# A recommendation tower: a ninth one-hot table, rows dealt to partitions in blocks, and the steps interleaved

### What is the reference?

```python
e = jnp.stack([tbl_0[ids[:, 0]], ..., tbl_25[ids[:, 25]]], axis=1)      # (2048, 26, 128)
combined = jnp.concatenate([dense[:, None, :], e], axis=1)              # (2048, 27, 128)
inter = jnp.einsum('bnd,bmd->bnm', combined, combined)[:, TRIU_I, TRIU_J]
h = jnp.concatenate([dense, inter, dense], axis=1)                      # (2048, 607)
h = jnp.maximum(h @ W_top1 + b_top1, 0.0)                               # 512
h = jnp.maximum(h @ W_top2 + b_top2, 0.0)                               # 256
y = h @ W_top3
```

### What does the change do?

- Nine tables are one-hot (the ninth has 1250 rows), 17 are gathered: 76 chunks of one-hot rows a step instead of 66, 18 transposed slots a side instead of 19.
- A table's row r lies in partition r // chunks instead of r % 125, so that a partition loads one contiguous block.
- One-hot matrices go through one ring of ten units of two chunks, each with its own signal, instead of three buffers of a whole table.
- The loop's step holds the Gram products and the layers of step i with transposes and one-hot products of step i + 1 between them; side 1's transposes end the step, side 0's stand ahead of layer 1.
- ScalarE makes all copies from the transposes' banks. Pairs have one buffer a side. Indices are loaded in two parts. The result is stored step by step.
- At the start, two staging places lie in side 1's row buffer, so side 1's first gathers wait for the split of six tables.

The core of the diff (TensorE's and DVE's order, the ring, the table's layout):

```diff
-    OH = 3
+RING = 10
+PAIR = 2
-            return (hot[h].rearrange("(c p) d -> p c d", p=R), h % TABLE_PLACES,
+            return (hot[h].rearrange("(p c) d -> p c d", p=R), place,
...
+                for u in units_of(h):
+                    pe.wait_ge(onehot_ready, f * U + (u + 1))
+                    for n in range(PAIR):
+                        c = UNITS[u][1] + n
+                        for x in range(2):
+                            last = nc.tensor.matmul(o, table[h][x][0:R, c, :], onehot[0:R, u % RING, n, :],
+                                                    start=c == x == 0, stop=c == CH[h] - 1 and x == 1)
+                    last.then_inc(onehot_used, 1)
...
-                for side in range(SIDES):
-                    for q in range(len(GROUPS)):
-                        transpose_group(i, side, q)
-                for side in range(SIDES):
-                    products(i, side)
-                for side in range(SIDES):
-                    transpose_pairs(i, side)
-                for m in range(M1):
-                    layer1(i, m)
-                if not last:
-                    hot_rows(i, 0)
-                for m in range(M2):
-                    layer2(i, m)
-                if not last:
-                    hot_rows(i, 1)
-                layer3(i)
-                if not last:
-                    for m in range(2, len(LOTS)):
-                        hot_rows(i, m)
+                f = i + 1
+                products(i, 0)
+                products(i, 1)
+                if more:
+                    hot_table(f, 0)
+                transpose_pairs(i, 0)
+                if more:
+                    hot_table(f, 1)
+                transpose_pairs(i, 1)
+                if more:
+                    transpose_groups(f, 0, (0, 1))
+                    hot_tables(f, (2, 3))
+                    transpose_groups(f, 0, range(2, len(GROUPS)))
+                layer1(i)
+                if more:
+                    hot_tables(f, (4, 5))
+                layer2(i)
+                if more:
+                    hot_table(f, 6)
+                layer3(i)
+                if more:
+                    hot_tables(f, range(7, LOTS[-1][0]))
+                    transpose_groups(f, 1, (0, 1))
+                    hot_tables(f, LOTS[-1])
+                    transpose_groups(f, 1, range(2, len(GROUPS)))
...
+            first, second = units_through(1), units_through(5)
...
+                if more:
+                    onehots(f, range(0, first))
                 triangle(i, 0)
-                for side in range(SIDES):
-                    dense_parts_of(i, side)
                 triangle(i, 1)
+                if more:
+                    onehots(f, range(first, first + 2))
+                pairs_low(i, 0)
+                if more:
+                    onehots(f, range(first + 2, first + 4))
+                pairs_low(i, 1)
+                if more:
+                    onehots(f, range(first + 4, second))
                 split_hidden1(i)
+                if more:
+                    dense_parts_of(f, 0)
+                    onehots(f, range(second, U))
+                    dense_parts_of(f, 1)
...
-N_HOT = 8
+N_HOT = 9
```

More of the change, by code:

```diff
@@ L64, in dlrm_tower, with units_of, units_through @@
     CH = [t.shape[0] // R for t in hot]
-    assert all(t.shape[0] % R == 0 for t in hot)
-    AHEAD = 2
-    OH = 3
-    PER_VISIT = 512 // SB
-    OH_CHUNKS = [max(CH[o::OH]) for o in range(OH)]
-    LOTS = [range(h, min(h + PER_VISIT, HOT)) for h in range(0, HOT, PER_VISIT)]
-    NT = 3
[L76 to L79, removed]
+    assert all(t.shape[0] % R == 0 and c % PAIR == 0 for t, c in zip(hot, CH))
+    PER_LOT = 512 // SB
+    LOTS = [range(h, min(h + PER_LOT, HOT)) for h in range(0, HOT, PER_LOT)]
+    UNITS = [(h, c) for h in range(HOT) for c in range(0, CH[h], PAIR)]
+    U = len(UNITS)
+    IDS_EARLY = 4
+    def units_of(h):
+        return [u for u, unit in enumerate(UNITS) if unit[0] == h]
+    def units_through(h):
+        return units_of(h)[-1] + 1
+    NT = 3
+    LATE = range(3, len(LOTS) - 1)
+    VISITS = [("hot", 0, 0), ("T", 0, 0), ("T", 0, 1), ("hot", 0, 1)] \
+        + [("T", 0, q) for q in range(2, len(GROUPS))] + [("hot", 0, 2)] + [("hot", 0, m) for m in LATE] \
+        + [("T", 1, 0), ("T", 1, 1), ("hot", 0, len(LOTS) - 1)] + [("T", 1, q) for q in range(2, len(GROUPS))]
+    assert sorted(VISITS) == sorted([("T", s, q) for s in range(SIDES) for q in range(len(GROUPS))]
+                                    + [("hot", 0, m) for m in range(len(LOTS))])
+    BANK = [n % NT for n in range(len(VISITS))]
     per_step = [BANK.count(k) for k in range(NT)]
-    before_loop = [BANK[-len(LOTS):].count(k) for k in range(NT)]
+    transposed = [sum(1 for v, b in zip(VISITS, BANK) if v[0] == "T" and b == k) for k in range(NT)]
     def visit(i, what, side, q):
@@ L93, in filled @@
         k = BANK[n]
-        return k, i * BANK[:SIDES * len(GROUPS)].count(k) + BANK[:n + 1].count(k)
-    def on_scalar(side, q):
-        return (q + side) % 2 == 0
+        return k, i * transposed[k] + sum(1 for v, b in zip(VISITS[:n + 1], BANK) if v[0] == "T" and b == k)
     ctx = ExitStack()
@@ L121, in dlrm_tower @@
         ident = sb("ident", [P, P])
-        row_no_int = sb("row_no_int", [P, max(CH)], int32)
-        row_no = sb("row_no", [P, max(CH)])
+        sizes = sorted(set(CH))
+        row_no_int = [sb(f"row_no_int{n}", [P, n], int32) for n in sizes]
+        row_no = [sb(f"row_no{n}", [P, n]) for n in sizes]
         ids_wide = sb("ids_wide", [P, HOT, SB], int32)
-        onehot = [sb(f"onehot{o}", [P, OH_CHUNKS[o], SB], fp32r) for o in range(OH)]
+        onehot = sb("onehot", [P, RING, PAIR, SB], fp32r)
         table = [[sb(f"table{h}_{x}", [P, CH[h], D], fp32r) for x in ("high", "low")] for h in range(HOT)]
@@ L132, in dlrm_tower @@
         b2s = sb("b2s", [P, M2])
[L135 to L141, removed]
+        stage = sb("stage", [P, max(max(CH) * D, 2 * H1, SIDES * PLACES + SB)])
+        pairs = [stage[:, s * PLACES:(s + 1) * PLACES] for s in range(SIDES)]
+        y_row = stage[0:1, SIDES * PLACES:SIDES * PLACES + SB]
+        rows_flat = rows[1][:, :, :].rearrange("p n d -> p (n d)")
+        A, B_, SCRATCH, STAGE, HID2 = range(5)
+        places = [rows_flat[:, 0:8 * D], rows_flat[:, 8 * D:16 * D], scratch[:, :], stage[:, :],
+                  hid2[:, :, :].rearrange("p m b -> p (m b)")]
+        PLACE_OF = [A, B_, SCRATCH, STAGE, A, B_, SCRATCH] + [STAGE] * (HOT - 7)
+        IN_ROWS = 6
         bankT = [pb(f"bankT{k}") for k in range(NT)]
@@ L202, in dlrm_tower @@
         SPLITS = [tables_part(h) for h in range(HOT)] + [
[L203 to L207, removed]
+            weights_part(w_pairs[:, 0:half, :], SCRATCH, [wp[x][:, 0:half, :] for x in range(2)], H1),
+            weights_part(w_pairs[:, half:C, :], HID2, [wp[x][:, half:C, :] for x in range(2)], H1),
+            weights_part(w2, SCRATCH, [w2s[x][:, :, :] for x in range(2)], H2),
+            weights_part(w_dense, STAGE, [wd[x][:, :] for x in range(2)], H1)]
         WHOLES = len(SPLITS)
@@ L257, in _ @@
             load_whole(1)
+            load_ids(0, (IDS_EARLY, HOT), ids_late_loaded)
             sp.dma_start(idx[:, 1:TILES, :], cold_ids[:, 1:TILES, :]).then_inc(idx_loaded, 16)
             load_dense(0, 0)
-            load_dense(0, 1)
-            for n in range(2, WHOLES):
+            load_whole(2)
+            load_whole(3)
+            for n in range(4, WHOLES):
                 load_whole(n)
-            for dst, src in ((w3s[:, :], w3), (b1s[:, :], b1), (b2s[:, :], b2)):
-                sp.dma_start(dst, src).then_inc(small_loaded, 16)
@@ L265, in _ @@
-            with sp.Fori(0, STEPS - 1) as i:
-                for side in range(SIDES):
[L268 to L276, removed]
+                if n == IN_ROWS:
+                    for dst, src in ((w3s[:, :], w3), (b1s[:, :], b1), (b2s[:, :], b2)):
+                        sp.dma_start(dst, src).then_inc(small_loaded, 16)
+                    sp.wait_ge(split_ready, IN_ROWS)
+                    load_dense(0, 1)
@@ L278, in _ @@
+            refill(0)
+            refill_late(0)
+            with sp.Fori(1, STEPS - 1) as f:
+                refill(f)
+                store(f - 1)
+                refill_late(f)
+            store(STEPS - 2)
+            store(STEPS - 1)
+            sp.wait_ge(y_stored, STEPS * 16 + 16)
         @block.gpsimd
@@ L293, in gather_group @@
                         ).then_inc(rows_loaded[side][q], 16)
-            for i in range(STEPS):
+            for f in range(STEPS):
                 for side in range(SIDES):
-                    if i == 0 and side == 0:
+                    if f == 0 and side == 0:
                         pool.wait_ge(first_idx_loaded, 16)
-                    elif i == 0 and side == 1:
+                    elif f == 0 and side == 1:
                         pool.wait_ge(idx_loaded, 16)
```

(171 more changed lines are left out.)

131 lines of the change are left out of this document (70 added, 61 removed).

### What does the profiler show before the change?

How to read it: one execution, slowest core, us unless ns; L and a number is a source line. 1 busy time by engine, 2 the same in 40 slices (tenths; PEclk the granted TensorE clock), 3 DMA queues, 4 the chain that set the end, 5 groups by cost and what they waited for, 6 DMA issues and landing times.

```text
span 470.4 us, 14167 instructions
## 1 busy us (share of the span) xinstructions
PE 345.7 (73%) x6112; PEld 311.7 (66%) x6112; DVE 286.3 (61%) x808; ACT 123.3 (26%) x189; POOL 275.4 (59%) x295
## 2 busy tenths in 40 slices
PE   0306447235998699869986998699869985998466
PEld 0206346234996599659965997499749974997465
DVE  2137466125955598469845984599459955985221
ACT  1012136100225022502250225023501360126002
POOL 6727603777306777677767775777677757771000
PEclk9999677855999799979998899889988999899659
DMA  3954560442103722361124223921262229210000
GB/s 97 106 141 137 133 214 25 80 124 54 28 2 68 123 55 55 64 128 53 50 61 118 67 56 57 118 70 50 62 99 85 56 57 107 82 50 17 4 3 1
DMA packets 29461, 34.79 MB, mean 74 GB/s; under 512 B 5705, under 2 KB 24323, under 8 KB 29443
## 3 DMA queue, kind: packets, MB, share of 16 engines
q1 hardware_dynamic: 20228, 15.66, 20.0%
q0 software_dynamic: 9216, 18.89, 14.4%
HBM read 34.52 MB, written 0.01 MB: 73 GB/s over the span
## 4 chain that ended last, share of the span: by engine, by line
PE 62%; DMA 12%; DVE 9%; issue 8%; ACT 7%; SPq 2%; ACTq 0%; DVEq 0%
PE bankT L321 24%; DMA stages<-in_tbl 9%; PE bankH L365 7%; PE bankH L351 6%; PE bankH L366 6%; PE gram L351 6%; PE bankH L367 6%; ACT featT L439 4%; PE bankT L337 4%; DMA square<-in_tbl 3%; PE bankZ L360 3%; DVE featT L439 2%; DVE square L563 2%; DVE pairsT_low L577 2%; PE bankH L397 2%
## 5 line engine op out<-in xcount | busy, mean ns | idle before, releaser
L290 POOL DMA_INDIRECT rows<-in_tbl,idx x288 | 274.6, 954 | 149.3 <-issue 85.0
L544 DVE TENSOR_SCALAR onehot<-ids_wide,row_no 125x256 fp32r<-125x256 int32 x528 | 162.7, 383 | 29.3 <-DMA ids_wide<-in_hot_ids 22.2
L321 PE MATMUL bankT<-onehot,table_high 125*128 125x256 f32 x528 | 136.7, 297 | 48.0 <-DVE table_low L530 44.9
L321 PEld LDWEIGHTS bankT<-onehot,table_high 125*128 125x128 f32 x528 | 106.4, 202 | 52.7 <-DVE table_low L530 32.7
L321 PE MATMUL bankT<-onehot,table_low 125*128 125x256 f32 x528 | 134.7, 293 | 0.0
L321 PEld LDWEIGHTS bankT<-onehot,table_low 125*128 125x128 f32 x528 | 106.7, 202 | 0.0
L439 DVE COPY featT<-bankT 128x512 f32<-128x512 f32 (+1 forms) x40 | 44.6, 1133 | 40.1 <-PE bankT L337 39.5
L461 ACT COPY featT<-bankT 128x256 f32<-128x256 f32 x64 | 38.2, 715 | 88.6 <-PE bankT L321 88.6
L337 PE MATMUL bankT<-ident,rows 128*128 128x128 f32 x304 | 45.5, 286 | 12.4 <-ACT featT L461 3.3
L337 PEld LDWEIGHTS bankT<-ident,rows 128*128 128x128 f32 x304 | 34.2, 145 | 22.8 <-issue 14.3
L439 ACT COPY featT<-bankT 128x512 f32<-128x512 f32 (+1 forms) x40 | 44.5, 1157 | 7.3 <-PE bankT L337 7.0
(11 more groups left out here) (52 smaller groups left out, 337.8 us busy)
## 6 DMA issues: line engine op xcount, KB each, us to landing
ids_wide<-in_hot_ids SPq DMA_DIRECT2D x7, 1024.0 KB, 16.4
rows<-in_tbl,idx POOLq DMA_INDIRECT x288, 2.5
stages<-in_tbl SPq DMA_DIRECT2D x3, 500.0 KB
rows<-in_dense SPq DMA_DIRECT2D x16, 64.0 KB, 1.8
hid_whole<-in_tbl SPq DMA_DIRECT2D x2, 500.0 KB
square<-in_tbl SPq DMA_DIRECT2D x2, 500.0 KB
ids_wide<-in_hot_ids SPq DMA_DIRECT2D x1, 896.0 KB, 20.9
stages<-in_tbl SPq DMA_DIRECT2D x1, 625.0 KB
```

The source lines that it names most:

```text
L290: nc.gpsimd.indirect_dma_start(rows[side][:, slot, :], None, cold[f][:, :], bass.IndirectOffsetOnAxis(ap=idx[:, i * SIDES + side, f:f + 1] ...
L321: last = nc.tensor.matmul(o, table[h][x][0:R, c, :], onehot[h % OH][0:R, c, :], start=c == x == 0, stop=c == CH[h] - 1 and x == 1)
L544: last = nc.vector.tensor_scalar(onehot[h % OH][0:R, c, :], ids_wide[0:R, h, :], row_no[0:R, c:c + 1], None, ALU.is_equal)
```

### How fast was the old version?

| what | before |
|---|---|
| device time, median of 3 (lowest to highest) | 471.88 us (470.77 to 474.6) |
| profiled execution, its time / its span | 472.24 us / 470.4 us |
| mean granted TensorE clock | 0.883 |
| busy: TensorE / DVE / ScalarE / GpSimd | 345.7 / 286.3 / 123.3 / 275.4 us |
| DMA packets, of these under 2 KB | 29461, 24323 |

### What happened to the run time?

Run time went up by 6.1%.

The changed kernel takes 500.39 us (499.76 to 501.95) against 471.32 us beside it: 1.0607 times as long, 95% interval 1.0559 to 1.0654. The forecast was a gain.

The account below looks back on a forecast made before the run. TensorE's order of work was to bound each step, GpSimd's 42.5 us staying below: 47.67 − 3.7 − 2.2 − 2 + 2.4, plus 1.3 of waits, gave 43.5 us; 72 + 17 + 7 × 43.5 + 36 gave 429 us, range 412 to 446.

Parts of the forecast that it names:

- A slow first step: First pass of TensorE's loop: 17 us beyond the seven steady periods, seen before the change and kept once.
- The way to no gain: DVE's 76 comparisons of 0.31 us outlast TensorE's 18 us; short ring stalls steps 6 us, ending 471; within 1% 0.03.
- The pass itself: Steady step of the loop: 47.67 us falls to 43.5 us, set by TensorE's own order of work.
- the filled hole: Behind the Gram products: one-hot products fill idle time, saving 3.7 us, and layer 1 at the upper clock saves 2.2.
- The added table: One-hot products on TensorE: 20 more a step, adding 2.4 us.
- Waits for a free bank: TensorE in each step: ScalarE alone copies, so 1.3 us of waits are added.
- spread transposes: TensorE in each step: 36 transposes spread between other products hide some 2 us of copies.
- The ends: Time around the steady passes: start at 72 us, slow first step 17 us, last step 36 us.
- Start of the Gram products: Before the loop: put at 72 us instead of 83.81; ninth table costs, larger pieces and early transposes give.
- Excess of the first pass: First pass of the loop: 17 us over the steady period, kept from before.
- Last step: The final step, behind the seven periods: 36 us, kept from before.

### Why was the prediction wrong?

The forecast was 429 us; the kernel took 500.39. The main cause: TensorE's loop body grew a little, from 1561 to 1630 instructions, and with its head where it fell it reached over eight blocks of 256 instructions instead of seven, and was fetched from memory again in every pass. With the head alone moved to the start of a block, all work and all waits kept, the changed kernel took 429.47 us; 66 instruction packets became 13.

It took both, the longer body and the place of its head. Worked out from the rows before the first stop, the head lay at slot 84 of a block (84 instructions behind its start) before the change and at slot 206 after it. The body of 1630 at slot 84 would end at 1714, and the body of 1561 at slot 206 at 1767, both within seven blocks (1792); 206 + 1630 = 1836 is not.

What failed, step by step:

- **A slow first step, taken as a cost at the loop's entry alone.** The forecast saw 17 us lost in the first pass before the change, kept them once, and let all other passes run at the pace of their work, with nothing for fetching code. Of those 17 us, 16.5 were three stops (13.31, 1.39 and 1.78 us) in the pass that fetched the loop's code for the first time, and the change made every pass pay for a fetch: 56.1 us a pass against 43.65 with the head moved. TensorE's waits on nothing but its own instructions at the Gram products were 77.9 us in the span, and 12.8 us with the head moved. That is 65.1 of the 72.9 us between the two spans. The remaining 7.8 were not measured apart; most of them likely go with the clock: the half-idle Gram products ran at a mean granted clock of 0.52, and the one-hot products behind them still at 0.81, where the version with the moved head has 1.00 in both places.
- **The way to no gain was sought in the wrong place.** It was to be DVE, whose comparisons are slower than the products that use them. With the head moved, TensorE's products waited 5.1 us in all for one-hot matrices over the whole span; a ring of ten units was enough.
- **The pass itself was right, but for the fetch.** Forecast 43.5 us, measured 43.65 in the six passes after the first, with the head moved. The gain of the filled hole was put at 3.7 us of idle and 2.2 of clock; with the hole opened again alone, the kernel took 463.6 us, 4.9 us a pass more. The added table was put at 2.1 us a pass on TensorE (2.4 of products, 0.3 of transposes less); with eight tables, and GpSimd's first gathers let go early, TensorE-bound passes took 41.4 us, 2.25 less. Waits for a free bank were put at 1.3 us a pass; with the head moved TensorE waited 1.0 for ScalarE's copies. The 2 us that spread transposes should hide were not measured apart.
- **The ends were off both ways.** Start of the Gram products: 80.1 us, not 72 (67.6 with eight tables, so the ninth costs 12.5 there). Excess of the first pass: 51.7 − 43.65 = 8 us, not 17. Last step: 33.5 us, not 36. Together 80.1 + 8 + 7 × 43.65 + 33.5 = 427.2, the span measured with the head moved. That the time then meets the forecast is in part luck: the ends' errors, 8 us one way and 11.5 the other, cancel.

That the number of blocks decides, and not what the change added, shows in the kernel before: its head moved to slot 208 of a block (seven blocks) left it within 1% at 472.0 us, to slot 239 (eight, by eight instructions) made it 606.03 us, with 67 packets. A hint of the branch that closes the loop, emitted at its top, brought that to 472.19 us (one execution) and the changed kernel to 429.45 us, both still over eight blocks. So eight blocks can stay on the engine, with the hint. Without it, a pass that is fetched again takes nine instruction packets, one more than its body has blocks: so in all six later passes of the changed kernel and of the kernel before at slot 239, and in the slow passes at slot 170, while a fast pass takes none. The likely reason is that without the hint the fetch runs on past the loop's end and puts out a block that the next pass needs; which block the ninth is, no run shows. With the changed kernel's head at slot 150 (seven blocks) it took 430.12 us, at slot 170 (eight, by eight instructions) 461.84 us (one execution each), with two slow passes of six: at the very edge the refetch is not sure, and why is open.

The Trainium skill, "Runtime: NRT & Kernel Launch", section "Instruction fetch mechanics", gives TensorE 128 KiB of instruction memory, filled in blocks of 16 KiB or 256 instructions, and says that a taken branch whose target is not in the current window of two pages must fetch that page first. The trace agrees on the block: 16 KB a packet, a stop every 128 rows of two instructions. It does not agree on a window of two: bodies over seven blocks, and with the hint over eight, stayed through all later passes with 12 or 13 packets in the whole execution. The page also calls the cost of a block's end mostly hidden; here it was not, at 1.3 to 2.5 us a block in the Gram products, which use up 256 instructions in 2 us.

### What carries over to other kernels?

Compare the instruction queue's packets of two profiles first: 12 against 66 pointed at the cause before any theory of the work did. Count the instructions of a loop's body on its busiest engine, weight loads and waits included, and where it comes near eight blocks of 256, hint the closing branch or place the head; a few instructions more, or a head in another place, can cost more than the change they belong to. Suspect a fetch behind stops that end on nothing but "issue" (on no other engine and no transfer that the profile names) at equal counts of instructions, whatever the line they fall on, and look at the packets of the same stretch. And when two engines are near the pace, see which one the start leaves behind: with the head moved nine tables took 429.47 us and eight 418.54, and eight with GpSimd's first gathers let go early 406.58.

### What did the runs show of the hardware?

- Eight instructions over the end of the seventh block cost the kernel before 134 us on top of 472; the hint gave all of it back (472.19 us, one execution).
- A pass that was fetched again took nine packets of 16 KB for a body over eight blocks, and a pass that stayed took none.
- The price of a refetched block is not fixed. It was 1.3 to 2.5 us in the changed kernel, and up to 11.45 us in the kernel before at slot 239, where 1024 KB of indices were under way.
- Half-idle Gram products drew the granted clock from 1.00 to a mean of 0.52, between the levels of 1.2 and 2.4 GHz close to the lower one, and the products behind them began there; with the same products running through in 7.8 to 8.3 us it stayed at 1.00.
